# Mamba's scan and B-C products on 64x64 quarters of the matmul array, tokens of two tiles interleaved

## The diff under test

The blocks of `products`, the mask and the weights keep two sequences instead of four, so that they are 64 wide instead of 128. Each product of a group and tile (64 rows, 128 weight columns, 128 moving columns) becomes two of 64 by 64 (one for each pair of sequences, `r`), written to partitions 0 to 63 or 64 to 127. A scan matmul (128 rows, 64 weight columns, 128 moving columns) becomes two with 64 rows, 64 weight columns and 64 moving columns, whose results go to the two banks of `pM` by `r`; a scan now takes both banks, and waits for the whole skip_add of the group before it. The two `products` calls become one call, placed where the first was, and the two `masked` operations become one. The tokens of the two tiles are interleaved column by column (`tile(q)`), so that convolution, transposes, sums and output product read every second column. `gate(u, 7)` moves behind `scan(u, 4)`.

```diff
--- before.py
+++ after.py
@@ -999,7 +999,8 @@
         r_ = sb("m_r", [P, 3, MH * L])
         dec = sb("dec", [P, 2, MH * L])
         xc = sb("xc", [P, CC, W2])
-        gm = sb("gm", [P, 2, MG * P])
+        gm = sb("gm", [P, 2 * MG * MP])
+        causal2 = sb("causal2", [P, MP])
         sz = sb("sz", [P, CH, W2])
         wz_in = sz[:, :, :].rearrange("p (c j) n -> p c (j n)", c=DC)
         gv = sb("gv", [P, 2, MG])
@@ -1007,7 +1008,7 @@
         gr = sb("gr", [P, 2, MG])
 
         xt = sb("xt", [P, 2, 2, W2])
-        wt = sb("wt", [P, 2, 2, HPG, P])
+        wt = sb("wt", [P, 2, 2, HPG, MP])
         pA = ctx.enter_context(nc.psum_tensor("m_pA", [P, 512], F32))
         pC = [ctx.enter_context(nc.psum_tensor(f"m_pC{i}", [P, 512], F32)) for i in range(2)]
         pZ = ctx.enter_context(nc.psum_tensor("m_pZ", [P, 512], F32))
@@ -1032,6 +1033,7 @@
         (xrT_ps, dt_ps, m_ps, conv_ps, z_ps, g_ps, xt_ps, y_ps, ss_ps, ssT_ps, o_ps) = (
             sem(n) for n in ("xrT_ps", "dt_ps", "m_ps", "conv_ps", "z_ps", "g_ps", "xt_ps", "y_ps", "ss_ps",
                              "ssT_ps", "o_ps"))
+        scans = sem("scans")
         FREE = 1
         ACC = 5
         NCP = CC // 2
@@ -1047,19 +1049,27 @@
 
             return xc[:, j, :]
 
-        def masked_at(g):
-
-            return (g % 2) * 512 + (g // 2) * P
+        def masked_at(g, q):
+
+            return (g % 2) * 512 + q * 256 + (g // 2) * MP
+
+        def tile(q):
+
+            return slice(q, W2, 2)
+
+        def half_tile(r, q):
+
+            return slice(r * P + q, (r + 1) * P, 2)
 
         def weights(eng, g, q):
 
 
             return eng.tensor_tensor(
-                wt[:, g % 2, q, :, :].rearrange("p h (b t) -> p h b t", b=BT),
-                gm[:, q, masked_at(g):masked_at(g) + P].rearrange("p (b t) -> p b t", b=BT).unsqueeze(1)
-                .broadcast_to((P, HPG, BT, L)),
+                wt[:, g % 2, q, :, :].rearrange("p h (b t) -> p h b t", b=2),
+                gm[:, masked_at(g, q):masked_at(g, q) + MP].rearrange("p (b t) -> p b t", b=2).unsqueeze(1)
+                .broadcast_to((P, HPG, 2, L)),
                 dec[:, q, HPG * g * L:HPG * (g + 1) * L].rearrange("p (h t) -> p h t", h=HPG).unsqueeze(2)
-                .broadcast_to((P, HPG, BT, L)), ALU.mult)
+                .broadcast_to((P, HPG, 2, L)), ALU.mult)
 
         def passes(body):
 
@@ -1115,7 +1125,7 @@
                         pool.tensor_tensor(d, d, dt[:, q, :].unsqueeze(2).broadcast_to((P, MH, L)),
                                            ALU.mult).then_inc(dec_ok, 1)
                     pool.wait_ge(dec_ok, 2 * u + 2)
-                    pool.wait_ge(gm_ok, 2 * u + 2)
+                    pool.wait_ge(gm_ok, u + 1)
                     group_weights(u, 0)
                     group_weights(u, 1)
                     for g in range(MG):
@@ -1140,7 +1150,7 @@
 
                     act.wait_ge(conv_ps, NCP * u + s + 1)
                     if s == 0:
-                        wait(act, g_ps, 2 * u)
+                        wait(act, g_ps, u)
                     for i in range(2):
                         j = 2 * pair(s) + i
                         act.activation(conv_out(j), pC[s % 2][:, i * W2:(i + 1) * W2], ACT.Identity,
@@ -1162,7 +1172,8 @@
                     for c in range(DC):
 
                         for x in (xrT[:, c, :], xrTs[:, 0, c, :].bitcast(F32R)):
-                            act.activation(x, pA[:, c * W2:(c + 1) * W2], ACT.Copy,
+                            act.activation(x.rearrange("p (n q) -> p q n", q=2),
+                                           pA[:, c * W2:(c + 1) * W2].rearrange("p (q n) -> p q n", q=2), ACT.Copy,
                                            scale=norm_w[:, c:c + 1]).then_inc(xrT_ok, 1)
 
                 def dt_exp(u):
@@ -1330,8 +1341,8 @@
                     for k in range(1, TAPS):
                         for i in range(2):
                             j = 2 * pair(s) + i
-                            out = conv_out(j).rearrange("p (b l) -> p b l", l=L)[:, :, k:L]
-                            new = pC[s % 2][:, i * W2:(i + 1) * W2].rearrange("p (b l) -> p b l", l=L)[:, :, 0:L - k]
+                            out = conv_out(j).rearrange("p (b l) -> p b l", l=2 * L)[:, :, 2 * k:2 * L]
+                            new = pC[s % 2][:, i * W2:(i + 1) * W2].rearrange("p (b l) -> p b l", l=2 * L)[:, :, 0:2 * (L - k)]
                             if k > 1:
 
                                 own_.settled(back=1 if i == 0 or k < TAPS - 1 else 0)
@@ -1341,23 +1352,24 @@
                             else:
                                 ins.then_inc(taps_ok, 1)
 
-                def masked(u, q):
-                    dve.wait_ge(g_ps, 2 * u + q + 1)
-                    tt(gm[:, q, :].rearrange("p (g n) -> p g n", g=MG),
-                       pM[:, :].rearrange("p (g n) -> p g n", g=MG),
-                       sh.causal[:, :].unsqueeze(1).broadcast_to((P, MG, P)), ALU.mult).then_inc(gm_ok, 1)
+                def masked(u):
+                    dve.wait_ge(g_ps, u + 1)
+                    tt(gm[:, :].rearrange("p (g n) -> p g n", n=MP),
+                       pM[:, :].rearrange("p (g n) -> p g n", n=MP),
+                       causal2[:, :].unsqueeze(1).broadcast_to((P, 2 * MG, MP)), ALU.mult).then_inc(gm_ok, 1)
 
                 def group_weights(u, g):
                     if g == 0:
-                        dve.wait_ge(gm_ok, 2 * u + 2)
+                        dve.wait_ge(gm_ok, u + 1)
                         dve.wait_ge(dec_ok, 2 * u + 2)
                     weights(dve, g, 0).then_inc(wv_ok, 1)
 
                 def skip_add(u, g):
                     dve.wait_ge(y_ps, MG * u + g + 1)
+                    y = pM[:, :].rearrange("p (r n) -> p r n", r=2)
                     for i in range(2):
-                        stt(xc[:, 2 * g + i, :], xc[:, 2 * g + i, :], dskip[:, 2 * g + i:2 * g + i + 1],
-                            pM[:, (g % 2) * 512 + i * W2:(g % 2) * 512 + (i + 1) * W2], ALU.mult, ALU.add
+                        x = xc[:, 2 * g + i, :].rearrange("p (r n) -> p r n", r=2)
+                        stt(x, x, dskip[:, 2 * g + i:2 * g + i + 1], y[:, :, i * P:(i + 1) * P], ALU.mult, ALU.add
                             ).then_inc(yadd_ok, 1)
 
                 def gate_norm(u):
@@ -1397,8 +1409,7 @@
                     if more:
                         norms(u + 1)
                     taps(u, AHEAD + 2)
-                    masked(u, 0)
-                    masked(u, 1)
+                    masked(u)
                     group_weights(u, 0)
                     taps(u, AHEAD + 3)
                     group_weights(u, 1)
@@ -1437,6 +1448,7 @@
                 def gate_weights_low(c):
                     dve.wait_ge(wzh_ok, c + 1)
                     low_part(dve, wz[:, 1, c, :], wz_in[:, c, :], wz[:, 0, c, :]).then_inc(wzl_ok, 1)
+                own_(tt(causal2[:, :], sh.causal[:, 0:MP], sh.causal[:, MP:P], ALU.add))
                 norms(0)
                 gate_weights_low(0)
                 dt_raw(0)
@@ -1492,20 +1504,21 @@
                                             start=(part == 0), stop=(part == 1))
                     ins.then_inc(m_ps, 1)
 
-                def products(u, q):
-
-                    if q == 0:
-                        pe.wait_ge(silu_ok, NCP * u + AHEAD)
-                        pe.wait_ge(dec_e, 2 * u + 2)
-                    else:
-                        pe.wait_ge(gm_ok, 2 * u + 1)
-                    tok = slice(q * P, (q + 1) * P)
-                    for k in range(CB):
-                        for half in range(2):
-                            rows = slice(half * MN, (half + 1) * MN)
-                            ins = pe.matmul(pM[:, half * 512 + k * P:half * 512 + (k + 1) * P],
-                                            xc[rows, CH + k, tok], xc[rows, CH + CB + k, tok],
-                                            start=True, stop=True)
+                def products(u):
+
+                    pe.wait_ge(silu_ok, NCP * u + AHEAD)
+                    pe.wait_ge(dec_e, 2 * u + 2)
+                    pe.sem_inc(scans, 1)
+                    for q in range(2):
+                        for k in range(CB):
+                            for r in range(2):
+                                tok = half_tile(r, q)
+                                for half in range(2):
+                                    rows = slice(half * MN, (half + 1) * MN)
+                                    at = half * 512 + q * 256 + k * MP
+                                    ins = pe.matmul(pM[r * MP:(r + 1) * MP, at:at + MP],
+                                                    xc[rows, CH + k, tok], xc[rows, CH + CB + k, tok],
+                                                    start=True, stop=True)
                     ins.then_inc(g_ps, 1)
 
                 def x_t(u, g):
@@ -1517,24 +1530,27 @@
                     for q in range(2):
```

(30 more changed lines are left out.)

## The program it belongs to

```python
H, P, N, G, K = 32, 64, 64, 8, 4            # heads, head size, state, groups, taps
D_INNER = H * P                             # 2048
x = _rmsnorm(hidden_states, norm_w)
proj = jnp.einsum('bsd,de->bse', x, in_proj_w)      # z, xBC, dt_raw
xc = ...                                    # causal depthwise conv of xBC, 4 taps, + conv_b
xBC = _silu(jnp.swapaxes(xc, 1, 2))         # xs (32 heads x 64), Bg, Cg (8 groups x 64)
dt = jax.nn.softplus(dt_raw + dt_bias)
dA = jnp.exp(dt * A)
def step(h, inp):
    x_t, B_t, C_t, dA_t, dt_t = inp
    h = dA_t[..., None, None] * h + (dt_t[..., None] * x_t)[..., None] * B_t[:, :, None, :]
    y_t = jnp.einsum('bhpn,bhn->bhp', h, C_t)
    return (h, y_t)
y = scan(step) + D[None, None, :, None] * xs
g = y * _silu(z)                            # then an RMS norm in each of 8 groups
out = residual + jnp.einsum('bsd,de->bse', g, out_proj_w)
```

## Baseline

| | before |
|---|---|
| median of 3 runs | 1185.39 us (1183.63 to 1186.41) |
| the profiled execution's own time | 1182.29 us |
| its span | 1180.6 us |
| mean granted clock of PE | 0.965 |
| PE busy | 1057.5 us (90%) |
| PEld busy | 910.7 us (77%) |
| DVE busy | 915.2 us (78%) |
| ACT busy | 673.9 us (57%) |
| POOL busy | 634.3 us (54%) |

### Its profile

The page is one execution under the profiler, slowest core; times in us unless marked ns, Lnnn a source line. Parts: engine busy times, 40 slices in busy tenths (PEclk is TensorE's granted clock), DMA queues, the critical chain, the costliest instruction groups (busy, mean ns, idle before and its releaser), DMA issues. The chain is left out here.

```text
span 1180.6 us, 29634 instructions
## 1 busy us (share of the span) xinstructions
PE 1057.5 (90%) x10332; PEld 910.7 (77%) x10332; DVE 915.2 (78%) x2290; ACT 673.9 (57%) x1553; POOL 634.3 (54%) x696
## 2 busy tenths in 40 slices
PE   5799999999999999759999999999999999993666
PEld 4588888888888888648888888888888888882354
DVE  6667676777767777678798887979888797877896
ACT  5565565555556666347556474655647366550575
POOL 4766666666666777625537464553736445372000
PEclk9799999999999999969999999999999999998698
DMA  6111111111222220010000000000000000001001
GB/s 225 63 37 38 45 37 37 38 42 53 71 76 63 64 65 29 2 72 1 1 0 0 0 0 0 0 0 0 0 0 0 0 0 0 1 1 58 10 27 36
DMA packets 32825, 35.25 MB, mean 30 GB/s; under 512 B 13776, under 2 KB 22416, under 8 KB 32528
## 3 DMA queue, kind: packets, MB, share of 16 engines
q1 hardware_dynamic: 32784, 34.73, 9.8%
HBM read 31.57 MB, written 3.15 MB: 29 GB/s over the span
## 5 line engine op out<-in xcount | busy, mean ns | idle before, releaser
L1338 DVE SCALAR_TENSOR_TENSOR xc<-m_pC,conv_w,xc 128x248 f32<-128x248 f32 (+2 forms) x576 | 223.6, 458 | 10.7 <-ACT xc L1146 10.6
L666 ACT ACTIVATE prob<-a_pS,nmax 128x257 f32<-128x257 f32 x256 | 119.5, 473 | 176.4 <-DVE nmax L713 158.8
L1146 ACT ACTIVATE xc<-m_pC,conv_b,conv_w 128x256 f32<-128x256 f32 x192 | 97.9, 562 | 137.0 <-PE m_pC L1468 137.0
L1468 PE MATMUL m_pC<-m_xrTs,w_high 128*128 128x256 f32 x768 | 150.1, 298 | 17.5 <-DVE xc L1338 11.0
L1468 PEld LDWEIGHTS m_pC<-m_xrTs,w_high 128*128 128x128 f32 x768 | 115.2, 193 | 29.5 <-DVE xc L1338 14.5
L1057 POOL TENSOR_TENSOR wt<-gm,dec 128x512 f32<-128x512 f32 x64 | 89.6, 1404 | 81.3 <-DVE gm L1346 69.2
L65 POOL TENSOR_TENSOR kT<-kT_in,kT 128x257 fp32r<-128x257 f32 x128 | 88.8, 694 | 70.2 <-ACT kT L654 69.9
L1108 POOL TENSOR_TENSOR m_r<-las,upto 128x1024 fp32r<-128x1024 f32 x32 | 60.6, 1914 | 122.1 <-PE m_pT L1490 68.4
L1100 POOL TENSOR_TENSOR sz<-xc,sz 128x512 f32<-128x512 f32 x64 | 95.6, 1496 | 53.1 <-DVE xc L1359 52.5
L713 DVE TENSOR_REDUCE nmax<-a_pS 128x2 f32<-128x514 f32 x128 | 88.7, 693 | 38.8 <-PE a_pS L873 37.7
L65 POOL TENSOR_TENSOR ctxT<-ctxT_in,ctxT 128x512 fp32r<-128x512 f32 x64 | 75.9, 1186 | 74.4 <-DVE ctxT L60 74.4
(11 more groups left out here) (218 smaller groups left out, 2417.9 us busy)
## 6 DMA issues: line engine op xcount, KB each, us to landing
ctx_rows<-in_ctx SPq DMA_DIRECT2D x64, 256.0 KB, 2.7
w_stage<-in_in_w SPq DMA_DIRECT2D x8, 388.0 KB, 3.2
x_all<-in_x SPq DMA_DIRECT2D x4, 512.0 KB, 6.5
w<-in_w SPq DMA_DIRECT2D x2, 1024.0 KB, 9.8
w_out<-in_out_w SPq DMA_DIRECT2D x4, 512.0 KB, 3.8
sz<-in_in_w SPq DMA_DIRECT2D x2, 1024.0 KB, 6.0
out<-f_y SPq DMA_DIRECT2D x16, 128.0 KB, 1.7
w1T_dram<-w1T SPq DMA_DIRECT2D x1, 512.0 KB, 2.6
```

Source lines behind the costliest of these rows:

```text
L666: act.activation(prob[:, i, g, 0:S], pS[:, half, 0:S], ACT.Exp, bias=nmax[:, i, c, half:half + 1], accum_out=rsum[:, i, g:g + 1]).then_inc ...
L1146: act.activation(conv_out(j), pC[s % 2][:, i * W2:(i + 1) * W2], ACT.Identity, bias=conv_b[:, j:j + 1], scale=conv_w[:, j, TAPS - 1:TAPS]) ...
L1338: ins = stt(out, new, conv_w[:, j, TAPS - 1 - k:TAPS - k], out, ALU.mult, ALU.add)
L1468: ins = pe.matmul(pC[s % 2][:, i * W2:(i + 1) * W2], w[:, c, col:col + P].bitcast(F32R), xrTs[:, xp, c, :].bitcast(F32R), start=(n == 0 an ...
```

## A guess before measuring

PE was taken to bound the Mamba phase; 2.1 us gained, 0.9 us of standing and 0.4 us given back net 1.6 us a pass, 13 us over eight passes: 1172 us, 8 times in 10 between 1154 and 1194.

## Measured

| | before | after |
|---|---|---|
| median | 1184.88 us (1183.63 to 1186.41, 6 runs) | 1177.12 us (1175.11 to 1180.04, 6 runs) |
| the profiled execution: span | 1180.6 us | 1175.1 us |
| mean granted clock of PE | 0.965 | 0.959 |

The account below looks back on a forecast made before the run.

Parts of the forecast that it names:

- PE bounds the phase, and halved mask and weights count little: Mamba phase, one pass of 68 us: PE busy 64.29 us, DVE 58.01, POOL 35.07; shorter mask and weights alone gain little.
- A quarter's record costs 26 ns: Scans and products: 26 ns per 64x64 record, so a scan takes 0.83 us, not 1.03, and products 1.66, not 2.18.
- the 32 ns of no gain: Scans and products: the time per quarter record at which doubling the record count wins nothing.
- 2.1 us were forecast as the gain of a pass: PE's stream in one pass: eight scans gain 1.6 us and products 0.5 us.
- Scan 4 stands 0.9 us for skip_add 3: End of a pass: scan 4, ready at 771.4, waits about 0.9 us for skip_add 3, which runs until 772.30.
- POOL's and DVE's shorter work gives back 0.4 us of waits at the end of a pass: End of a pass: shorter work on POOL and DVE removes some waits, perhaps 0.4 us.
- The only new wait is the one for skip_add 3: PE's stream in a pass: the wait for the previous skip_add, about 0.9 us, is the only new wait counted.
- The forecast net of 1.6 us a pass: Mamba pass: 2.1 us gained, about 0.9 lost standing, perhaps 0.4 given back; eight passes make 13 us.
- The strongest way to the other side in the forecast: Scans and products: quarter weight loads do not overlap, 40 ns a record, 3.3 us more a pass, about 1212 us; slower 0.20.

## Afterwards

### Why the forecast had the sign right, and its size near by luck

The main cause of the measured outcome: products and scans on quarters of the array run side by side with their neighbours in other quarters, and so twice the number of instructions takes little more than half the time (a scan sorted so that four matmuls in a row share a quarter took 1.46 us). At the full clock a scan fell from 1.03 to 0.62 us (eight a pass) and the products of a pass from 2.18 to 1.15 us. Of these 4.3 us a pass only 0.4 reached the end of a typical pass (68.85 to 68.44 us). The product gate 7 now stands behind scan 4, so ScalarE delivered the next pass's tokens 2.5 us later, and PE's clock fell behind the gaps, which cost 1.4 us. With gate 7 alone put back in front of scan 4, the kernel took 1156.4 us instead of 1177.1, and a pass 64.9 us.

Point by point:

- **PE bounds the phase, and halved mask and weights count little.** The second half is right for the change as made: with each weights operation done twice it took 1178.8 us, which is the same. It is not a general truth of this kernel: with gate 7 in front the same doubling cost 6 to 8 us (1156.4 to 1164.3, about 6 by the ratios), through GpSimd's low part of the next tokens and through the clock, and not through the scans' own wait for weights. The first half misses a stretch: from gate 7 to head_dt, the first product of the next pass, ScalarE's queue sets the time. It needs 3.6 us from gate 7's result to the last of the next tokens in the kernel before, in the change as made, and with gate 7 in front alike, and the quick scans in that stretch win nothing.
- **A quarter's record costs 26 ns.** Mis-sized: 19.4 ns in scans and 18 in products. The estimate was put between attention's 22.5 ns, with four 128x32 pieces of the array, and the 32 ns of no gain; it should have stayed at the row that was measured, or below. So 2.1 us were forecast as the gain of a pass, and the trace shows 4.3, less about 0.2 in the transposes, whose records went from about 107 to about 115 ns with every second column read. That this overlap of neighbours is the mechanism is supported by sorting the scan's matmuls by quarter: 45.6 ns a record and 1234.9 us in one run. The sorting also keeps more records in a row on one PSUM bank; attention's matmuls, which stay on one bank but change the column group, take 22.5 ns, so the bank alone is not the reason. The Trainium skill, "TensorEngine Tiling (Array Packing)", Key Properties, says that tiles operate independently, weight loads too; this trace agrees for 64x64.
- **Scan 4 stands 0.9 us for skip_add 3.** Right in place and cause; 1.15 us measured. Skip_add 3 starts when VectorE's taps of the convolution end, so a quicker scan 3 and quicker transposes only wait longer for it.
- **POOL's and DVE's shorter work gives back 0.4 us of waits at the end of a pass.** PE's wait of 0.9 us a pass for POOL's low part of the tokens did go, but not through shorter work: it is also gone with the weights done twice, and in the kernel before with only gate 7 moved.
- **The only new wait is the one for skip_add 3.** This step failed. The forecast put the move of gate 7 at nothing for the other engines. ScalarE, which carries out a fixed order, got gate 7 2.5 us later behind scan 3 (4.25 us instead of 1.73), stood 3.11 us, and delivered the copy for scan 5 and the next tokens late, so that PE stood 0.45 us and 1.63 us (0.20 us before at the second place). The kernel before with only gate 7 moved took 1190.8 us against 1182.9 beside it, the order's cost without any quarter.
- **The granted clock.** Not foreseen at all. PE fell to 0.50, which is 1.2 GHz, for 3.4 us or more in six of seven passes, in a typical one behind 3.2 us of standing spread over three gaps. Filler transposes in those gaps kept it at 1.00 and cut a pass from 68.44 to 67.0 us, with scan 4 and head_dt as far behind scan 3 as without them. Small matmuls alone do not bring it down: with gate 7 in front all of them are there and the clock stays up, and with large ones and gate 7 late it fell in four passes of seven. Gaps are not all of it either: with the scans sorted by quarter PE stood 1.65 us over the three gaps and the clock stayed down for 6.8 us. The Trainium skill, "TensorE: Matmul & The Clock Gate", Why this matters for your kernels, advises against PE-idle gaps between bursts of matmuls; this trace agrees, and here no single gap was over 1.63 us.

The forecast net of 1.6 us a pass, 13 us in all, thus stands on two errors of opposite sign, a gain taken at half its size and a loss of which two of three parts were missing. That they nearly cancelled is luck. The typical pass gained 0.4 us, and the total 7.8 us. In the two profiles the 5.5 us are made up so (sums are a product near the end of each pass): 0.1 up to the first pass's sums, 2.6 in the next six passes, 1.5 in the last pass (which has no next tokens to wait for), 1.2 behind it. On either side one of the six passes was over 1.3 us longer than the typical one, through the clock.

The strongest way to the other side in the forecast, records of 40 ns through weight loads that do not overlap (1212 us), did not occur.

Left open: why the clock fell in some passes of the kernels with a late gate or doubled weights and not in others, and why the feed-forward layer gets its clock back at different moments (its stretch was 114.8 to 121.1 us over the kernels, so that differences of a few us between kernels can come from there). Neither was tried by itself. What the new wait of a scan for the whole previous skip_add costs without the late gate was not tried alone either; with gate 7 in front, scans stood for skip_add only twice in 515 us, 1.7 us together.

### What to carry to other kernels

Small matmuls of at most 64 rows and 64 weight columns are worth laying out so that each matmul uses another quarter than the one ahead of it; the order within the burst is part of the gain (0.62 or 1.46 us for the same 32 records). When a burst gets shorter, or a product is moved, go through the queue of every engine that follows it, ScalarE here, and ask what else waits behind that product. Read the granted clock next to the waits: here three short gaps close together cost their own length and then another 1.4 us through the clock behind them.

### What the runs showed of the hardware

- 64 fp32 records of 64x64 with 64 columns started every 18 ns, weight loads included, when each matmul (two records) uses another quarter than the one before. With four matmuls in a row on one quarter, scans took 45.6 ns a record instead of 19.4.
- Writing a scan's results to every second column of PSUM did not show: 19.4 ns a record, against 18 ns for products written without gaps. The same scan with contiguous writes was not run. Reading every second fp32 column for transposes cost about 8 ns a record, 107 to 115. The Trainium skill, "SBUF — State Buffer", its note on SBUF cachelines, has non-contiguous PSUM access slow matmuls significantly; at this stride this trace does not show it.
- The granted clock fell to 1.2 GHz after gaps of 1.15, 0.45 and 1.63 us within 8 us, and fp32 transposes as filler in the gaps (0.9 and 1.3 us) kept it at 2.4 GHz. With slower scans (45.6 ns a record) between gaps of 0.38, 0.45 and 0.82 us it fell too, for 6.8 us.
